# Routing of six of eight half batches laid into the attention of later batches, the last two behind it in the same block

**Profile.** The page is one execution under the profiler, slowest core; times in us unless marked ns, Lnnn a source line. Parts: engine busy times, 40 slices in busy tenths (PEclk is TensorE's granted clock), DMA queues, the critical chain, the costliest instruction groups (busy, mean ns, idle before and its releaser), DMA issues. The chain is left out here.

```text
span 1179.2 us, 20621 instructions
## 1 busy us (share of the span) xinstructions
PE 1024.2 (87%) x6026; PEld 603.6 (51%) x6027; DVE 794.7 (67%) x2467; ACT 541.9 (46%) x866; POOL 455.3 (39%) x579
## 2 busy tenths in 40 slices
PE   4898999999999999999937887524999999999995
PEld 2454433333333333333214665413888888888884
DVE  3657688888888888888215888876555555555553
ACT  1553466666666666666821122153333333333331
POOL 1333322222222222222231677760555555555554
PEclk9999999999999999999976666555999999999998
DMA  4496284444444444440035666530444444444443
GB/s 151 141 224 148 95 126 65 65 64 65 65 65 65 66 68 65 73 57 11 16 96 194 234 233 224 190 126 19 76 81 81 81 81 82 79 83 81 78 82 50
DMA packets 84566, 116.21 MB, mean 99 GB/s; under 512 B 13609, under 2 KB 60846, under 8 KB 83346
## 3 DMA queue, kind: packets, MB, share of 16 engines
q1 hardware_dynamic: 67794, 88.30, 32.6%
q0 software_dynamic: 16704, 27.08, 12.7%
HBM read 74.40 MB, written 40.60 MB: 98 GB/s over the span
## 5 line engine op out<-in xcount | busy, mean ns | idle before, releaser
L566 ACT ACTIVATE att_prob<-att_ps 128x384 f32<-128x384 f32 (+2 forms) x384 | 298.8, 812 | 135.9 <-PE att_ps L492 131.6
L423 PE MATMUL att_ps<-att_ks,att_qs 96*128 96x512 bf16 (+3 forms) x768 | 242.9, 331 | 16.5 <-DVE att_negmax L697 12.8
L695 DVE CUSTOM_DVE_ANT_0 att_masked<-att_ps,mask 128x128 bf16<-128x128 f32 (+3 forms) x512 | 234.8, 484 | 21.7 <-PE att_ps L423 20.7
L492 PE MATMUL att_ps<-att_qs,att_ks 98*128 98x512 bf16 (+3 forms) x768 | 234.0, 328 | 1.7 <-ACT att_prob L566 1.3
L652 POOL TENSOR_SCALAR_AFFINE_SELECT att_prob<-att_prob 128x256 f32<-128x256 f32 x256 | 104.1, 407 | 338.3 <-ACT att_prob L566 336.6
L697 DVE TENSOR_REDUCE att_negmax<-att_ps 128x1 f32<-128x512 f32 x256 | 176.1, 688 | 41.8 <-PE att_ps L423 40.4
L423 PEld LDWEIGHTS att_ps<-att_ks,att_qs 96*128 96x128 bf16 x768 | 74.5, 97 | 225.2 <-issue 65.1
L469 PE MATMUL att_ps<-att_prob,att_vs 128*32 128x512 f32 (+3 forms) x1536 | 163.4, 497 | 1.9 <-POOL att_prob L652 0.8
L1428 POOL DMA_INDIRECT exp_gb<-batch_gates,exp_batch x71 | 69.6, 981 | 167.8 <-DVE exp_y L1445 89.5
L1419 POOL DMA_INDIRECT out<-exp_y,exp_token x71 | 112.9, 1590 | 29.0 <-issue 21.2
L1339 PE MATMUL exp_ps<-wuh,exp_xth 128*128 x284 | 120.1, 423 | 1.1 <-DVE exp_xtl L1450 1.1
(11 more groups left out here) (166 smaller groups left out, 1537.6 us busy)
## 6 DMA issues: line engine op xcount, KB each, us to landing
att_qs<-q_parts SPq DMA_DIRECT2D x96, 128.0 KB, 4.6
att_ks<-k_parts SPq DMA_DIRECT2D x96, 128.0 KB, 7.1
exp_x<-x_by_expert SPq DMA_DIRECT2D x71, 129.0 KB, 2.1
wu<-in_wu SPq DMA_DIRECT2D x8, 1024.0 KB, 7.4
q_parts<-prj_parts SPq DMA_DIRECT2D x16, 384.0 KB, 2.5
k_parts<-prj_parts SPq DMA_DIRECT2D x16, 384.0 KB, 2.6
prj_x<-in_x SPq DMA_DIRECT2D x8, 512.0 KB, 5.1
o_heads<-att_out_sb SPq DMA_DIRECT2D x128, 32.0 KB
```

Source lines behind the costliest of these rows:

```text
L423: return nc.tensor.matmul(ps[:, bank, 0:n], qs[g][0:PRODUCTS * DH, head, qt * P:(qt + 1) * P], ks[g][0:PRODUCTS * DH, head, k0:k0 + n], st ...
L492: ins = nc.tensor.matmul(ps[:, bank, at:at + width], ks[g][0:ROWS, head, kt * P:(kt + 1) * P], qs[g][0:ROWS, head, q0:q0 + width], start=T ...
L566: nc.scalar.activation(prob[s % 2][:, head, 0:n], ps[:, ST + 2 * (c % 2):ST + 2 * (c % 2) + 2, :].rearrange("p a n -> p (a n)")[:, 0:n], A ...
L695: return nc.vector.tensor_tensor_reduce(masked[v][:, 0:n], ps[:, bank, 0:n], keep["mask"][:, BLK - n:], -1.0, -MASKED, ALU.add, ALU.min, out)
```

**Starting point.**

| | before |
|---|---|
| median of 3 runs (lowest, highest) | 1180.23 us (1179.56, 1181.6) |
| profiled execution: its time, its span | 1180.96 us, 1179.2 us |
| mean granted TensorE clock over the span | 0.915 |
| end of attention's last matmul (L469) | 598.0 us |
| last store of attention issued; first load of `route` issued | 600.4 us; 602.5 us |
| first projection operands divided (DVE L1106) | 619.7 us |
| last matmul of `route` (PE L998) | 777.3 us |
| first load of `experts` issued (SPq L1297) | 804.7 us |

**Computes.**

```python
mod = (silu(c) @ wmod).reshape(4, 6, 1, 256)
sa, ca, ga, sb, cb, gb = (mod[:, m] for m in range(6))
ga = (2 * (ga >= 0) - 1) * maximum(abs(ga), 0.25)
gb = (2 * (gb >= 0) - 1) * maximum(abs(gb), 0.25)
h = layernorm(x) * (1 + ca) + sa
x = x + ga * attention(h, wq, wk, wv, wo)          # causal, 16 heads
h = layernorm(x) * (1 + cb) + sb
xn = rms_norm(h) * norm_scale
scores = xn @ w_router.T                           # 8 experts
weights, idx = softmax(top_k(scores, 2)), top_k_indices
up = xn @ w_up[idx].T ; u, gate = split(up)        # 512 hidden
down = (u * silu(gate)) @ w_down[idx].T
x = x + gb * (sum(down * weights) + h)
```

**Modification.** The block `route` is gone; its work is in `front`. Half h (0 to 5) begins at step 24 (2h + 3) + 14, counted over all groups, and its operations lie at fixed steps behind that one: projections at 16 and 18, transposes at 32 and 34, scores at 38, ranks at 42, scatters from 66 on. Its PSUM results go through the ring of three banks. Halves 6 and 7 come behind attention's last step in the same block. The outputs of the last batch are copied into SBUF tiles directly and not to memory. The reciprocals of the sums come back from memory with each head's row repeated over its 16 partitions, where a matmul spread them before. ScalarE makes the normalised copy (`take_z`) and the copy scaled by the reciprocal root (`take_xn`). The norm scale is folded into the router's weights once and into the up weights as they are split. The split is in pieces of 128 x 1024: four in the last two groups and four in the last one, the other eight behind attention.

```diff
+HALVES, INSIDE = 2 * B, 2 * B - 2
+def first_step(h):
+    return STEPS * (2 * h + 3) + 14
+OP_AT, XT_AT, SC_AT, RK_AT = (16, 18), (32, 34), 38, 42
+AFTER = [("op", 6, 0), ("op", 6, 1), ("op", 7, 0), ("op", 7, 1), ("xt", 6, 0), ("xt", 6, 1), ("sc", 6), ("rk", 6),
+         ("xt", 7, 0), ("xt", 7, 1), ("sc", 7), ("rk", 7)]
...
 def ring_places():
...
+            order += route_entries(i, c)
+    return {entry: e for e, entry in enumerate(order + AFTER)}
...
+            def return_recips(h, n, heads):
...
+                sp.wait_ge(rt["recip_ready"], n + 1)
+                sp.dma_start(dram["recips"][b, u, 0:heads]..., sums[0:parts]).then_inc(rt["recip_stored"], 16)
+                sp.wait_ge(rt["recip_stored"], 16 * (n + 1))
+                for kc in range(KC):
+                    sp.dma_start(rc(h)[0:some * DH, kc], dram["recips"][...].unsqueeze(1).broadcast_to([some, DH, BLK]))
...
 # TensorE
+                for entry in route_entries(i, c):
+                    in_ring(entry)
...
+            for entry in AFTER:
+                in_ring(entry)
 # ScalarE, at steps behind the half's first
+                    if rel == 25 or rel == 26:
+                        take_z(h, rel - 25)
+                    if rel == XT_AT[0] or rel == XT_AT[1]:
+                        take_transposed(h, rel // XT_AT[1])
+                    if rel == 33 or rel == 35:
+                        take_squares(h, rel // 35)
+                    if rel == 44 or rel == 45:
+                        take_xn(h, rel - 44)
+                    if rel == 46:
+                        take_ratio(h)
+                    if rel == 47:
+                        copy_xn(h)
 # GpSimd
+                    if 66 <= rel < 66 + 2 * NB:
+                        scatter(h, rel - 66)
+                    if rel == 22:
+                        take_rstd(h)
+                    if rel == 42:
+                        take_rrms(h)
+                        take_product(h)
 # VectorE
+                    if rel == 3:
+                        take_recips(h, h + (h == INSIDE), H)
+                    if rel == 14 or rel == 15:
+                        divide(h, rel - 14)
+                    if rel == OP_AT[0] or rel == OP_AT[1]:
+                        add_x(h, rel // OP_AT[1])
+                    if rel == 19 or rel == 20:
+                        take_stats(h, rel - 19)
+                    if rel == 21:
+                        aggregate(h)
+                    if rel == 24:
+                        minus_mean(h)
+                    if rel == 28 or rel == 30:
+                        modulate(h, (rel - 28) // 2, 0)
+                    if rel == 29 or rel == 31:
+                        modulate(h, (rel - 29) // 2, 1)
+                    if rel == SC_AT:
+                        find_best(h)
+                    if rel == 40:
+                        choose(h)
+                    if rel == RK_AT:
+                        take_slots(h)
+                    if rel == 43:
+                        positions(h)
+                    if rel == 45:
+                        scale_gap(h)
+                    if rel == 46 or rel == 47:
+                        add_base(h, rel - 46)
+                    if rel == 48:
+                        columns(h)
+                m = (STEPS * i + c - STEPS * (GROUPS - 2) - 19) // 2
+                if c % 2 and 0 <= m < 2 * KC:
+                    up_low(m)
+                m = (STEPS * i + c - STEPS * (GROUPS - 1) - 8) // 2
+                if c % 2 == 0 and 0 <= m < 2 * KC:
+                    up_low(2 * KC + m)
 # VectorE behind attention: halves 6 and 7 interleaved, then the tile list as before
+            nc.vector.reciprocal(out_sb[0][:], out_sb[1][:]).then_inc(rt["last_recip_ready"], 1)
...
+            for m in range(6 * KC, 8 * KC):
+                up_low(m)
 # ScalarE behind attention, last
+            act.wait_ge(rt["base_ready"], 4 * B)
+            for m in range(6 * KC, 8 * KC):
+                if m == 7 * KC:
+                    act.wait_ge(rt["base_stored"], 16 * 2 * B)
+                up_high(m)
...
-def route(nc, keep, dram, w, halved):
...
```

More of the change, by code:

```diff
@@ L99, in first_places, with halves_at, route_entries @@
     return {entry: e for e, entry in enumerate(order)}
+HALVES, INSIDE = 2 * B, 2 * B - 2
+def first_step(h):
+    return STEPS * (2 * h + 3) + 14
+def halves_at(i, c, last=INSIDE):
+    return [(h, STEPS * i + c - first_step(h)) for h in range(last) if 0 <= STEPS * i + c - first_step(h) < 3 * STEPS + 2]
+OP_AT, XT_AT, SC_AT, RK_AT = (16, 18), (32, 34), 38, 42
+AFTER = [("op", 6, 0), ("op", 6, 1), ("op", 7, 0), ("op", 7, 1), ("xt", 6, 0), ("xt", 6, 1), ("sc", 6), ("rk", 6),
+         ("xt", 7, 0), ("xt", 7, 1), ("sc", 7), ("rk", 7)]
+def route_entries(i, c):
+    order = []
+    for h, rel in halves_at(i, c):
+        order += [("op", h, n) for n in range(2) if rel == OP_AT[n]] + [("xt", h, n) for n in range(2) if rel == XT_AT[n]]
+        order += [("sc", h)] if rel == SC_AT else []
+        order += [("rk", h)] if rel == RK_AT else []
+    return order
 def ring_places():
@@ L295, in front @@
             sign, size = early.sb("sign", [B, 2, D], F32), early.sb("size", [B, 2, D], F32)
-        prob = [pool.sb(f"prob{w}", [P, HPG, 2 * BANK], F32) for w in range(2)]
-        out_sb = [pool.sb(f"out_sb{w}", [P, BLK], F32) for w in range(2)]
+        prob = [pool.sb("prob0", [P, HPG, 2 * BANK], F32)]
+        with ExitStack() as soon:
+            late = Pool(nc, soon, "end")
+            late.sb("beside", [P, (keep["high_at"] + E * KC * 2 * HID * 4 + E * HC * D * 4 - nc.sbuf_base) // 4], F32)
+            xn_end = [late.sb(f"xn{k}", [P, NB, ROW], F32) for k in range(2)]
@@ new lines, in front @@
+        prob.append(pool.sb("prob1", [P, HPG, 2 * BANK], F32))
+        with ExitStack() as soon:
+            late = Pool(nc, soon, "end")
+            begin = late.sb("begin", [P, TILES, E], F32)
+            tile, te, tb, row = (late.sb(n, [P, TILES], F32) for n in ("tile", "te", "tb", "row"))
+        out_sb = [pool.sb(f"out_sb{w}", [P, BLK], F32) for w in range(2)]
+        rte = Pool(nc, ctx, "rte")
+        rows3, gate_row, wog = rte.sb("rows3", [P, 3, D], F32), rte.sb("gate_row", [P, D], F32), rte.sb("wog", [P, KC, D], F32)
@@ new lines, in front @@
+        ot_end1 = rte.sb("ot1", [P, KC, BLK], F32)
+        with ExitStack() as soon:
+            late = Pool(nc, soon, "end")
+            past = late.sb("past", [P, TILES, E], F32)
+            ntile, ends, whole = late.sb("ntile", [P, E], F32), late.sb("ends", [P, E], F32), late.sb("whole", [P, E], I32)
+        xr = [rte.sb(f"x{u}", [P, NB, D], F32) for u in range(2)]
+        xn_in = [rte.sb(f"xn{k}", [P, NB, ROW], F32) for k in range(2)]
+        base_in = rte.sb("base", [P, NB, D], F32)
@@ new lines, in in_ring, with project_out @@
+                ins.then_inc(s_done[v], 1)
+            def project_out(h, part, bank):
+                if part == 0:
+                    pe.wait_ge(rt["ot_ready"], 2 * (h + 1))
+                    pe.wait_ge(rt["wog_ready"], h // 2 + 1)
+                for n in range(2):
+                    at = (2 * part + n) * P
+                    for kc in range(KC):
+                        ins = nc.tensor.matmul(ps[:, bank, n * D:(n + 1) * D], ot(h)[:, kc, at:at + P], wog[:, kc], start=kc == 0, stop=kc == KC - 1)
+                return ins
@@ new lines, in transpose_half, with route_scores @@
+            def transpose_half(h, kc, bank):
+                pe.wait_ge(rt["h2_ready"], 2 * (h + 1))
+                for n in range(NB):
+                    ins = nc.tensor.transpose(ps[:, bank, n * P:(n + 1) * P], z(h)[:, n, kc * P:(kc + 1) * P], keep["ident"][:])
+                return ins
+            def route_scores(h, bank):
+                for kc in range(KC):
+                    pe.wait_ge(*used(("xt", h, kc)))
+                for n in range(NB):
+                    for kc in range(KC):
+                        ins = nc.tensor.matmul(ps[:, bank, n * E:(n + 1) * E], xnt(h)[:, kc, n * P:(n + 1) * P], wr[:, kc],
+                                               start=kc == 0, stop=kc == KC - 1)
+                return ins
@@ new lines, in ranks @@
+            def ranks(h, bank):
+                pe.wait_ge(rt["chosen_ready"], h + 1)
+                for n in range(NB):
+                    for m in range(n + 1):
+                        nc.tensor.matmul(ps[:, bank, n * E:(n + 1) * E], keep["before" if m == n else "ones"][:], chosen[h % 2][:, m],
+                                         start=m == 0, stop=m == n)
+                for m in range(NB):
+                    ins = nc.tensor.matmul(ps[:, bank, NB * E:(NB + 1) * E], keep["ones"][:], chosen[h % 2][:, m],
+                                           start=m == 0, stop=m == NB - 1)
+                return ins
@@ new lines, in take_xn @@
+            def take_xn(h, part):
+                if part == 0:
+                    act.wait_ge(rt["rrms_ready"], h + 1)
```

(188 more changed lines are left out.)

696 lines of the change are left out of this document (309 added, 387 removed).

**After the run.** Change in run time: -0.68%.

| | before | after |
|---|---|---|
| median (lowest to highest) of 5 runs each, taken together | 1179.69 us (1178.04 to 1181.6) | 1172.15 us (1169.24 to 1173.79) |
| ratio, 95% interval | | 0.9932 [0.9913, 0.9951] |
| span of the profiled execution; mean granted clock | 1179.2 us; 0.915 | 1171.1 us; 0.931 |
| first exponential of attention | 150.8 us | 175.7 us |
| start of the last copy of attention's output | 598.0 us | 728.5 us |

A forecast was written before the change was run, and what follows sets the result against it. TensorE and VectorE were taken to bound attention together; 598 us (attention's old end) + 69 (six halves) + 68 (stage behind attention) = 735 instead of 804.7, experts unchanged, giving 1111 us, range 1082 to 1142.

The forecast's parts named there:

- attention's old end at 598: Start of the sum: attention's last matmul ends near 598 us, with the experts' first load at 804.7 before the change.
- What bounds the kernel: In attention, 360 to 480 us: TensorE busy 117.4 of 120 us and VectorE 102.4, in order around a three-bank ring.
- A half's work: Added to attention per half: about 12 us of VectorE and 8 us of TensorE at full clock, taken as 11.5 us.
- The stage behind attention: After attention: one chain for two interleaved halves, then tile list and last splits, estimated at 68 us with 16 scatters.
- six halves, some 69 us: In attention: six of the eight halves moved in, at 11.5 us each, add some 69 us.
- its way to the other side: In attention: ring stalls make each of six halves cost over 23 us; at 25 us, 1192 us; slower given 0.04.
- the splits in the last group fall where VectorE is idle: In attention's last group: splits of the up weights fall in VectorE's idle time; no separate time added for them.

**Why the prediction was wrong, and where it was right.**

The forecast was 1111 us against 1180, from attention's old end at 598, plus 69 us that the six halves add to it, plus 68 us behind it. The measured time is 1172.15. The main cause of the small gain: the stage behind attention shrank by 136.8 us, nearly as forecast, and attention gave 130.5 us of it back, where 69 had been put in: it starts 24.9 us later, behind two small loads, and takes 105.6 us longer. The 61 us between forecast and measurement are nearly all in that one term.

- **What bounds the kernel** (TensorE and VectorE together, through a ring of three banks): right as to the two engines; the ring's part was not tried. With the disturbances taken away, 1.2 us more of VectorE's work in a group of 35.8 us cost 1.3 us, and 3.4 us more of TensorE's cost 3.5 (one execution of each; where the clock fell to 1.2 GHz for 3.4 us as well, VectorE's 1.2 us cost 2.7).
- **A half's work** (12 us of VectorE, 8 us of TensorE, 11.5 us of time): right, and only a little small. The 11.5 was chosen and not worked out from the 12 and the 8, so that it came so near is in part luck. Between a group of 28.5 us before and the undisturbed groups of 35.9 and 33.2 after, VectorE's busy time grows by 6.8 and 5.4 us, TensorE's by 4.8 and 3.3, and the time by 12.1 us a half. That is 72.6 us for six where 69 were said. (VectorE's four rows from 620 to 780 us add up to 122.5 us and not to 122.6, which changes nothing.)
- **The stage behind attention** (68 us): right in total. It is 69.9 us from the last copy of attention's output to the experts' first load. Its parts are less near: 16 scatters were named and 24 run there, 25.1 us of GpSimd, since the last inner half's eight fall behind attention too.
- **Missed altogether: the start of attention, 24.9 us.** The sum began from the old end and took the way to attention's first step as unchanged. But the change puts a product of the router's weights and the norm scale ahead of that step. Their two small loads are issued behind 24 loads of 128 KB in one queue, and VectorE waited 25.0 us for the second. With these two loads issued at 15 us, during the projections, and nothing else changed the kernel takes 1146.76 us, 25.4 less. That is the largest single piece of the miss. The rows to foresee it were the issue order in the diff and the old start of attention at 150.8 us, 9 us before the last of those loads was even issued (159.8); the prediction looked at neither.
- **Mis-sized: "six halves, some 69 us" as a pure price of work.** 23.4 us came on top in five odd groups. The prediction named such stalls, the reciprocals' trip through memory among them, only as its way to the other side, at 25 us a half, and gave them nothing in the sum. They have two causes. The first is the sums of the weights, which VectorE waits for in order at a fixed step, to take their reciprocals: it stood 3.7 and 3.9 us for their load in groups 3 and 13, which have 10.9 of the 23.4 us. In group 3 the load could be issued only when the stores before it were confirmed, 6.5 us after the last store's issue, behind q and k loads in the same queue. TensorE stood 3.6 and 4.1 us with it, and its clock then ran at 1.2 GHz for 3.4 and 6.8 us. With the reciprocals taken three steps later, besides the small loads first, the kernel takes 1129.90 us, 16.9 less than with the small loads alone; group 3 goes from 33.3 us back to 28.5. The second is VectorE's two multiplications of 32 numbers in each partition, which took 2.49 us beside GpSimd's long ones for 0.29 undisturbed, in groups 7 and 11, which have 10.6 of the 23.4 us; TensorE stood 2.4 and 2.3 us behind them. Moving them apart gives 10.4 us with the small loads first (1136.36), where the second multiplication took 1.30 us at most, but only 2.1 more on top of the later reciprocals (1127.81), a difference within the intervals. The prediction did not have this second cause at all.
- **Mis-placed: "the splits in the last group fall where VectorE is idle".** Groups 14 and 15 took 8.3 us more than their half's share. VectorE has room in group 15 (13.3 us busy of 31.8), but the split has a part on ScalarE (eight operations of 1.15 us) among the exponentials. In these two groups TensorE and its weight loads waited 7.2 and 19.0 us for exponentials (some of it at the same time), where they had waited 1.3 and 13.4 in the kernel before. The mean clock was 0.91 and 0.84, where it had been 1.00. That the splits are what costs it was not tried, so this cause stays open.

The account: 24.9 + 3.6 (six halves) + 23.4 + 8.3 + 1.3 (group 0 began at the low clock) + 1.9 (stage behind) = 63.4, less 1.8 us that the experts were shorter, gives 61.6 us for the 61.2 between forecast and median. With the first and the third term taken away or nearly so, the best kernel measured is 1127.81 us, inside the range (1082 to 1142) that had been given for the change; the changed kernel itself lies 30 us outside it.

VectorE's two short operations took 2.49 us for 0.29 and ended 0.04 us after GpSimd's long one. The Trainium skill, page "SBUF — State Buffer", section "Who interferes with whom", says that a VectorE instruction with two SBUF inputs and a GpSimd instruction that reads SBUF exclude each other, for the whole of the instruction that came first. The trace agrees. The Trainium skill, page "TensorE: Matmul & The Clock Gate", section "What's actually happening", says that the clock follows how busy the array has been recently, between 1.2 and 2.4 GHz. The trace agrees in direction: after 3.58 us without work the 512-column matmul took 0.61 us for 0.38, and without the waits the same groups ran at 1.00.

**What to carry to other kernels.**

When work is moved into a stage that is full, price three things apart: the work at its engines, each in-order wait that the moved work brings (at which step does the data land, and who stands behind the waiter), and what has to be loaded before the stage may start at all. The last is read from the issue order of the queue: here a load of 1 KB behind 3 MB cost as much as two of the moved halves. Where an engine that others wait for must itself wait for a trip through memory, leave several steps between the store and the use: three steps more gave 16.9 us here, although the stage behind attention grew by 2.5 us.

**What was not expected of the hardware.**

- A wait of TensorE costs more than its length. After 3.58 us without work the clock stood at 1.2 GHz for 3.4 us, after 2.36 us for 6.8 us. In group 13 TensorE waited 4.1 us and had the low clock for 6.8: step 18 took 5.7 us for 1.1, and the step after it still 2.9 for 1.6. The length of the wait does not give the length of the low clock, as the two lengths above show.
- Which groups are hit changes with small shifts: group 9 took 33.2 us in the changed kernel and 35.1 with the small loads first, group 11 38.3 and 35.4. Groups 4, 6, 8, 10 and 12, with a half's front part, took 35.8 us, to 0.1, in the changed kernel and in all four built from it with the same work.
